# Attention between two mixture-of-experts layers: values projected in token layout for two heads at a time, keys moved behind the fourth score tile, transposes and score tiles issued in pairs

## The chip, the cores and the metric

The kernel runs on one core of a Trainium2 chip. The metric is the device time of one execution in microseconds (us), the median of several runs. In the traces PE is the matrix engine (PEld its weight loads), ACT, DVE and POOL are the scalar, the vector and the GpSimd engine, and SP issues the DMA transfers. Matrix products read on-chip memory (SBUF) and write PSUM banks of 128 partitions x 512 floats.

## What is computed

Input x has 4 batches of 512 tokens with 256 features, 2048 tokens in all. The reference does a half-weighted mixture-of-experts layer, an attention layer and the same mixture-of-experts layer again, each on the layer-normalised x. Only the attention is touched:

```python
q = _mxfp4_matmul(x, wq_codes, wq_scales) + bq      # w = codes * repeat(scales, 32, axis=0)
k = _mxfp4_matmul(x, wk_codes, wk_scales) + bk
v = _mxfp4_matmul(x, wv_codes, wv_scales) + bv      # each 256 -> 16 heads x 128
scores = jnp.einsum('bqhd,bkhd->bhqk', q, k) / jnp.sqrt(jnp.float32(HEAD_DIM))
attn = jax.nn.softmax(scores, axis=-1)
out = jnp.einsum('bhqk,bkhd->bqhd', attn, v).reshape(B, S, NUM_HEADS * HEAD_DIM)
return _mxfp4_matmul(out, wo_codes, wo_scales) + bo
```

## The kernel before, in words

`macaron_layer` runs four stages one after another: `prepare` (weights and constants), `ffn`, `attention`, `ffn`. Between two stages all engines meet at a barrier. The attention's program is written out by hand, one instruction stream for each engine, and semaphores alone tie the streams together. Each engine takes its stream strictly in the order written.

Precision: each product is made of three (`mm3`, L1153 to L1155) of reduced-precision halves: high by high, high by low, low by high. So every operand exists twice. ACT writes the high half out of the PSUM bank, then DVE subtracts it from the same bank and writes the low half (`low`, L1347, and with a bias `low_biased`, L1351). Every intermediate value therefore goes PE, ACT, DVE and back to PE.

The work is cut into 64 units u, one for each head and batch (head outermost). A unit needs:

- queries and keys, head layout (128 features x 512 tokens): six products of 512 columns each, into banks `b_p[0]` and `b_p[1]` (`queries`, `keys`, through `project`)
- values: six products of 512 columns into `b_p[0]` (`values`), copied to `vT` by ACT with the bias, turned back into token layout by four 128x128 transposes into `b_p[1]` (`turn_values`, L1189), then split by ACT (`turned_values`, L1292) and DVE
- four score tiles of 128 queries x 512 keys, three products each, in two banks `b_s` in turn. DVE takes each row's maximum (`maxima`, L1362), ACT the exponential with its row sum (`exps`, L1299)
- four groups of four transposes of the exponentials (`turn_probs`, L1207) into two banks `b_t` in turn, split by ACT (`turned_probs`, L1306) and DVE (L1347) into `prT`
- four times three products of values and turned probabilities into `b_o` (`probs_values`), split into `oT` (`outputs`, ACT L1312)
- the output projection in two halves o = 0 and 1, each six products of 256 columns into the single bank `b_out` (`output`). DVE scales them by the reciprocal row sums and adds them to x (`add`, L1370, two instructions for a half). A half may be written only when the previous half's `add` has finished (semaphore `x_added`).

The program works two units ahead: step u turns the probabilities of u, scores u+1, projects u+2 and puts out u-1 and u-2. Within a step a group of transposes, a score tile and a value product follow each other four times, with one projection or output in each quarter. Steps 0 to 3 and 60 to 63 are written out and the 56 between are seven passes of a loop of eight steps (`schedule`). POOL makes the weights of a head from codes and scales (`weights`: multiply, L1129; high half, L1134; low half, L1136) after SP has loaded 1 MB in eleven transfers (`load`); the loading buffers `raw_c`, `raw_s` are single.

Of the kernel before, what the change touches and what calls it, by code (L numbers as in the profile page):

```python
# [56 lines left out]
def f32(ap):  # L57

    return ap.bitcast(F32)
# [204 lines left out]
def norm_buffers(m):  # L264
    return dict(stats=m.sb("ln_stats", [P, NT, 6]), mean=m.sb("ln_mean", [P, NT]), var=m.sb("ln_var", [P, NT]),
                tmp=m.sb("ln_tmp", [P, NT]), rstd=m.sb("ln_rstd", [P, NT]),
                xn=[m.sb(f"ln_xn{s}", [P, 2, D]) for s in range(2)])
# [783 lines left out]
def attention(nc, c, a, tag):  # L1051
# [4 lines left out]
    with ExitStack() as ctx:  # L1056
# [3 lines left out]
        nb, ns = norm_buffers(m), norm_sems(m)  # L1060
        raw_c = m.sb("raw_c", [P, 4, D])
        raw_s = m.sb("raw_s", [P, 4, D])
        w = [[m.sb(f"w{k}_{s}", [P, 4, D], F32R) for k in range(2)] for s in range(2)]
        qT = [[m.sb(f"qT{k}_{s}", [P, S], F32R) for k in range(2)] for s in range(2)]
        kT = [[m.sb(f"kT{k}_{s}", [P, S], F32R) for k in range(2)] for s in range(2)]
        vT = m.sb("vT", [P, S])
        v = [[m.sb(f"v{k}_{s}", [P, 4, HD], F32R) for k in range(2)] for s in range(2)]
# [12 lines left out]
        sems = ("raw_in w_mul w_hi w_ready bo_added s_done nmax_ready exp_done rinv_ready t_done pt_hi pt_lo pv_done "  # L1080
                "q_done q_hi q_lo k_done k_hi k_lo vT_done vT_sb v_done v_hi v_lo o_done o_hi o_lo out_done x_added passed")
        q = {n: m.sem(n) for n in sems.split()}
        block = ctx.enter_context(nc.Block())
        LOADS = 11

        def late(t, n):

            return not isinstance(t, int) or t >= n

        def schedule(eng, step):  # L1090

            for u in range(4):
                step(u, u)
            with eng.Fori(0, 7) as k:
                for j in range(4, 12):
                    step(8 * k + j, j)
            for u in range(60, U):
                step(u, u)

        def later(u, n):  # L1100

            return not isinstance(u, int) or u + n < U

        @block.sync
        def _(sp):
            def load(h):
                for n, name in enumerate(("wq", "wk", "wv")):
                    sp.dma_start(raw_c[:, n, :].rearrange("p (c f) -> p c f", c=DC),
                                 a[name + "_codes"].rearrange("(c p) f -> p c f", p=P)[:, :, bass.ds(h * HD, HD)]
                                 ).then_inc(q["raw_in"], 16)  # L1110
                    for k in range(DC):
                        rows = a[name + "_scales"][k * (P // BLK):(k + 1) * (P // BLK), bass.ds(h * HD, HD)]
                        sp.dma_start(raw_s[:, n, k * HD:(k + 1) * HD],
                                     rows.unsqueeze(1).broadcast_to([P // BLK, BLK, HD])).then_inc(q["raw_in"], 16)
                sp.dma_start(raw_c[:, 3, :], a["wo_codes"][bass.ds(h * HD, HD), :]).then_inc(q["raw_in"], 16)
                rows = a["wo_scales"][bass.ds(h * (HD // BLK), HD // BLK), :]
                sp.dma_start(raw_s[:, 3, :], rows.unsqueeze(1).broadcast_to([HD // BLK, BLK, D])).then_inc(q["raw_in"], 16)

            load(0)
            with sp.Fori(1, H) as h:  # L1120
                sp.wait_ge(q["w_ready"], h)
                load(h)

        @block.gpsimd
        def _(pool):
            def weights(h, s):

                pool.wait_ge(q["raw_in"], 16 * LOADS * (h + 1))
                pool.tensor_tensor(raw_c[:], raw_c[:], raw_s[:], ALU.mult).then_inc(q["w_mul"], 1)  # L1129
                pool.wait_ge(q["w_mul"], h + 1)  # L1130
                if late(h, 2):
                    pool.wait_ge(q["out_done"], 2 * B * (h - 1))
                apart(pool, q["passed"])
                pool.tensor_copy(w[s][0][:], raw_c[:]).then_inc(q["w_hi"], 1)  # L1134
                pool.wait_ge(q["w_hi"], h + 1)
                pool.tensor_tensor(w[s][1][:], raw_c[:], f32(w[s][0][:]), ALU.subtract).then_inc(q["w_ready"], 1)  # L1136

            norm_pool(pool, c, nb, ns)
            weights(0, 0)
# [4 lines left out]
            weights(1, 1)  # L1144
            with pool.Fori(1, H // 2) as k:
                for s in range(2):
                    weights(2 * k + s, s)

        @block.tensor
        def _(pe):  # L1150
# [6 lines left out]
            def project(bank, n, j):  # L1157

                b0, s = (j % 4) * S, (j // 4) % 2
                for d in range(DC):  # L1160
                    ins = mm3(bank[:], [t[:, n, d * HD:(d + 1) * HD] for t in w[s]], [t[:, d, b0:b0 + S] for t in xT],
                              d == 0, d == DC - 1)
                return ins

            def queries(u, j, hd):
                if j % 4 == 0:
                    pe.wait_ge(q["w_ready"], hd + 1)
                if late(u, 2):
                    pe.wait_ge(q["vT_sb"], u - 1)
                elif u == 1:  # L1170
                    pe.wait_ge(q["q_lo"], 1)
                project(b_p[0], 0, j).then_inc(q["q_done"], 1)

            def keys(u, j):
# [275 lines left out]
```

## Time and profile before

| what | value |
|---|---|
| median of 3 runs | 1410.6 us (1409.77 to 1412.48) |
| the profiled execution's own time | 1409.88 us |
| its span, first to last instruction | 1408.2 us |
| busy in the span: PE, DVE, ACT, POOL | 87%, 61%, 48%, 19% |
| granted PE clock, mean over the span | 0.92 of 2.4 GHz |

Read the span in stages: the first layer to about 248 us, then the attention's layer norm, its products from 277 us, the last addition at 1177 us, and the second layer. All that changes lies between 248 and 1178 us. Shares over the whole span mix these stages, so the rows below are taken from the attention alone.

### The profile page before, as it was taken

How to read it: one execution, taken by the hardware profiler on the slowest of the kernel's cores; microseconds unless marked ns; L12 is line 12 of the kernel's file. 1: busy time of each engine (PE TensorE's matmuls, PEld its weight loads, DVE VectorE, ACT ScalarE, POOL GpSimd, SP SyncE).
4: the chain of work that ended last, by engine and by line, in shares of the span. 5: the costliest groups of instructions: out<-in, count | busy, mean ns of one | idle time of the engine just before them, and what ended most of it. 6: DMA issues, size and time to landing. Idle time of an engine off the chain costs nothing. (4 is left out here: it accounts for less than half of the span.)

```text
span 1408.2 us, 21451 instructions
## 1 busy us (share of the span) xinstructions
PE 1223.6 (87%) x6985; PEld 993.0 (71%) x6985; DVE 855.8 (61%) x2009; ACT 675.0 (48%) x1392; POOL 273.2 (19%) x206
## 2 busy tenths in 40 slices
PE   3787893389999999999999999999999995687883
PEld 2676663267878878788888788888888874576653
DVE  3335556656666666676666666666667665234656
ACT  2222340156565656565655656566665552231440
POOL 2114356420100001001001010010010000123455
PEclk8678896599999999999999999999999997778996
DMA  6801754210101001001001011000010005701855
GB/s 241 303 1 34 208 192 181 53 37 1 31 1 31 27 2 30 21 9 30 9 21 30 0 30 29 1 30 17 13 30 0 0 1 196 237 0 34 250 198 193
DMA packets 107986, 96.86 MB, mean 69 GB/s; under 512 B 42672, under 2 KB 97696, under 8 KB 107936
## 3 DMA queue, kind: packets, MB, share of 16 engines
q1 hardware_dynamic: 100736, 70.00, 16.9%
q10 hardware_dynamic: 4128, 16.78, 2.9%
q0 software_dynamic: 3072, 9.44, 2.0%
q8 instruction: 28, 0.46, 0.1%
q14 instruction: 22, 0.18, 0.0%
HBM read 67.89 MB, written 28.31 MB: 68 GB/s over the span
## 5 line engine op out<-in xcount | busy, mean ns | idle before, releaser
L1347 DVE TENSOR_TENSOR at_prT<-at_b_t,at_prT 128x512 fp32r<-128x512 f32 x256 | 177.1, 692 | 238.8 <-ACT at_prT L1306 232.2
L1299 ACT ACTIVATE at_pr<-at_b_s,at_nmax 128x512 f32<-128x512 f32 x256 | 176.4, 689 | 207.4 <-DVE at_junk L1362 200.1
L1306 ACT ACTIVATE at_prT<-at_b_t 128x512 fp32r<-128x512 f32 x256 | 153.4, 599 | 142.4 <-PE at_b_t L1207 142.4
L1362 DVE TENSOR_SCALAR_CACHE_REDUCE at_junk<-at_b_s 128x512 bf16<-128x512 f32 x256 | 174.3, 681 | 1.2 <-PE at_b_s L1155 1.2
L1207 PE MATMUL at_b_t<-keep_ident,at_pr 128*128 128x128 f32 x1024 | 157.0, 276 | 11.7 <-ACT at_pr L1299 8.9
L1207 PEld LDWEIGHTS at_b_t<-keep_ident,at_pr 128*128 128x128 f32 x1024 | 120.1, 140 | 56.7 <-ACT at_pr L1299 34.8
L1153 PE MATMUL at_b_p<-at_xT,at_w 128*128 128x512 f32 x384 | 151.8, 395 | 1.8 <-DVE at_xT L306 1.5
L1155 PE MATMUL at_b_p<-at_xT,at_w 128*128 128x512 f32 x384 | 152.2, 396 | 0.0
L1154 PE MATMUL at_b_p<-at_xT,at_w 128*128 128x512 f32 x384 | 151.7, 395 | 0.0
L1153 PE MATMUL at_b_s<-at_kT,at_qT 128*128 128x512 f32 x256 | 121.6, 475 | 1.4 <-ACT at_pr L1299 1.4
L1370 DVE SCALAR_TENSOR_TENSOR keep_x<-at_b_out,at_rinv,keep_x 128x256 f32<-128x256 f32 x256 | 111.3, 476 | 2.3 <-PE at_b_out L1155 2.3
L1134 POOL CAST at_w<-at_raw_c 128x1024 fp32r<-128x1024 f32 x16 | 16.8, 1052 | 491.8 <-PE at_b_out L1155 491.4
L1153 PE MATMUL at_b_o<-at_prT,at_v 128*128 128x512 f32 x256 | 105.8, 413 | 1.9 <-DVE at_prT L1347 1.7
L1155 PE MATMUL at_b_s<-at_kT,at_qT 128*128 128x512 f32 x256 | 101.2, 395 | 0.0
L1155 PE MATMUL at_b_o<-at_prT,at_v 128*128 128x512 f32 x256 | 100.9, 394 | 0.0
L1154 PE MATMUL at_b_s<-at_kT,at_qT 128*128 128x512 f32 x256 | 100.3, 392 | 0.0
L1154 PE MATMUL at_b_o<-at_prT,at_v 128*128 128x512 f32 x256 | 100.1, 391 | 0.0
L1155 PEld LDWEIGHTS at_b_p<-at_xT,at_w 128*128 128x128 f32 x384 | 72.6, 189 | 16.5
L1153 PEld LDWEIGHTS at_b_p<-at_xT,at_w 128*128 128x128 f32 x384 | 72.8, 189 | 16.0 <-DVE at_xT L306 1.9
L1129 POOL TENSOR_TENSOR at_raw_c<-at_raw_c,at_raw_s 128x1024 f32<-128x1024 f32 x16 | 38.4, 2402 | 230.4 <-DMA at_raw_s<-in_wo_scales 230.4
L1154 PEld LDWEIGHTS at_b_p<-at_xT,at_w 128*128 128x128 f32 x384 | 72.7, 189 | 14.3
L439 PE MATMUL f_tb<-keep_dw,f_hT 128*128 128x256 f32 x128 | 41.0, 320 | 40.9 <-POOL f_hT L947 40.9
(187 smaller groups left out, 2645.7 us busy)
## 6 DMA issues: line engine op xcount, KB each, us to landing
zrows<-keep_zero ACTq DMA_DIRECT2D x2, 8192.0 KB, 26.4
f_raw<-zrows SPq DMA_DIRECT2D x32, 512.0 KB, 5.4
f_raw<-in_gate_w SPq DMA_DIRECT2D x32, 256.0 KB
f_raw<-in_up_w SPq DMA_DIRECT2D x32, 256.0 KB
f_raw<-in_down_w SPq DMA_DIRECT2D x64, 128.0 KB
rows<-f_xn SPq DMA_DIRECT2D x8, 512.0 KB, 5.2
keep_x<-in_x SPq DMA_DIRECT2D x1, 2048.0 KB, 12.2
at_raw_c<-in_wq_codes SPq DMA_DIRECT2D x16, 128.0 KB
```

The costliest lines, as they stand in the source:

```text
L439: pe.matmul(out, lhs[0], rhs[0], start=first, stop=False)
L1129: pool.tensor_tensor(raw_c[:], raw_c[:], raw_s[:], ALU.mult).then_inc(q["w_mul"], 1)
L1134: pool.tensor_copy(w[s][0][:], raw_c[:]).then_inc(q["w_hi"], 1)
L1153: pe.matmul(out, lhs[0], rhs[0], start=first, stop=False)
L1154: pe.matmul(out, lhs[0], rhs[1], start=False, stop=False)
L1155: return pe.matmul(out, lhs[1], rhs[0], start=False, stop=last)
L1207: ins = pe.transpose(b_t[kb % 2][:, i * P:(i + 1) * P], pr[j % 2][:, i, kb * P:(kb + 1) * P], c["ident"][:])
L1299: act.activation(pr[j % 2][:, i, :], b_s[i % 2][:], ACT.Exp, bias=nmax[:, j % 2, i:i + 1], scale=SCALE, accum_out=rsum[:, j % 2, i:i + 1]) ...
L1306: act.activation(prT[kb % 2][0][:], b_t[kb % 2][:], ACT.Copy).then_inc(q["pt_hi"], 1)
L1347: dve.tensor_tensor(dst, bank, f32(hi), ALU.subtract).then_inc(q[done], 1)
L1362: dve.tensor_scalar(junk[i % 2][:], b_s[i % 2][:], -SCALE, None, ALU.mult, ALU.min, accum_out=nmax[:, j % 2, i:i + 1]).then_inc(q["nmax_re ...
L1370: ins = dve.scalar_tensor_tensor(out=xs, in0=b_out[:, t * D:(t + 1) * D], scalar=rinv[:, j % 4, i:i + 1], in1=xs, op0=ALU.mult, op1=ALU.add)
```

## The change

Pairs of heads. A unit is now one of two heads of a pair, with u ordered by pair, then batch, then head. Weights are loaded and made for two heads: `load_qk` and `load_vo`, 1 MB in six transfers each, are followed by one `weights` call each. The buffers `raw_c`, `raw_s` are still single, so `load_vo` waits for the first call. `w` holds eight slices. The value bias comes as a row, by a transfer of its own into `bvb`.

Values in token layout. Tokens are the stationary operand and the weights of two heads (256 columns) the moving one, so nothing needs turning: a unit makes half of the tokens for both heads.

```diff
-            def values(u, j):
-                pe.wait_ge(q["q_lo"], u + 2 if later(u, 1) else U)
-                project(b_p[0], 2, j).then_inc(q["vT_done"], 1)
-            def turn_values(u):
...
-                    ins = pe.transpose(b_p[1][:, t * P:(t + 1) * P], vT[:, t * P:(t + 1) * P], c["ident"][:])
+            def values(n):
+                pe.wait_ge(q["q_lo"], n + 1)
+                for t in range(2):
+                    t0 = batch_of(n) * S + (2 * (n % 2) + t) * P
+                    for d in range(DC):
+                        ins = mm3(b_p[0][:, t * D:(t + 1) * D], [z[:, d, t0:t0 + P] for z in xT],
+                                  [z[:, 4 + d, :] for z in w[pair_of(n) % 2]], d == 0, d == DC - 1)
                 ins.then_inc(q["v_done"], 1)
```

DVE adds the bias out of the bank into SBUF (`vs`), ACT rounds that to the high half, and POOL instead of DVE makes the low half. DVE's and POOL's function:

```diff
+            def values(n):
...
+                dve.tensor_tensor(vs[n % 2][:], b_p[0][:].rearrange("p (t f) -> p t f", t=2),
+                                  bvb[pair_of(n) % 2][:].unsqueeze(1).broadcast_to([P, 2, 2 * HD]), ALU.add
+                                  ).then_inc(q["v_sum"], 1)
...
+            def values(n):
+                pool.wait_ge(q["v_hi"], n + 1)
...
+                pool.tensor_tensor(lo, vs[half][:].rearrange("p t f -> p (t f)"), f32(hi), ALU.subtract).then_inc(q["v_lo"], 1)
```

The order of a step on PE, now written out for all 64 steps without a loop:

```diff
-                for i in range(4):
-                    turn_probs(u, j, i)
-                    if later(u, 1):
-                        scores(u + 1, j + 1, i)
-                    if i > 0:
-                        probs_values(u, j, i - 1)
...
+                for half in range(2):
+                    for i in (2 * half, 2 * half + 1):
+                        turn_probs(u, i)
+                    for i in (2 * half, 2 * half + 1):
+                        if u + 1 < U:
+                            scores(u + 1, i)
+                    if half == 0:
+                        if u >= 2:
+                            output(u - 2, 1)
+                        if u + 2 < U:
+                            queries(u + 2)
+                        probs_values(u, 0)
+                        probs_values(u, 1)
+                        if u >= 1:
+                            output(u - 1, 0)
+                        if u + 2 < U:
+                            values(u + 2)
+                    else:
+                        if u + 2 < U:
+                            keys(u + 2)
+                        probs_values(u, 2)
+                        probs_values(u, 3)
```

On PE, the place where the first output half of u-1 is issued (`b_out` with `oT`; `b_p` is a projection, `b_o` the value product, `b_t` the transposes). Before, it stood behind the value projection and ahead of the last transposes:

```order
L1155 MATMUL at_b_p<-at_xT,at_w_0 128x512
L1223 REGISTER_ALU
L1153 MATMUL at_b_out<-at_w_1,at_oT_0 128x256
L1154 MATMUL at_b_out<-at_w_1,at_oT_0 128x256
L1155 MATMUL at_b_out<-at_w_1,at_oT_0 128x256
L1153 MATMUL at_b_out<-at_w_1,at_oT_0 128x256
L1154 MATMUL at_b_out<-at_w_1,at_oT_0 128x256
L1155 MATMUL at_b_out<-at_w_1,at_oT_0 128x256
L1207 MATMUL at_b_t<-keep_ident,at_pr 128x128 x4
```

Now it stands right behind the second value product of the step, and the value projection and the next eight transposes follow it:

```order
L1171 MATMUL at_b_o<-at_prT_1,at_v_1 128x512
L1172 MATMUL at_b_o<-at_prT_1,at_v_1 128x512
L1173 MATMUL at_b_o<-at_prT_1,at_v_1 128x512
L1171 MATMUL at_b_out<-at_w_1,at_oT_1 128x256
L1172 MATMUL at_b_out<-at_w_1,at_oT_1 128x256
L1173 MATMUL at_b_out<-at_w_1,at_oT_1 128x256
L1171 MATMUL at_b_out<-at_w_1,at_oT_1 128x256
L1172 MATMUL at_b_out<-at_w_1,at_oT_1 128x256
L1173 MATMUL at_b_out<-at_w_1,at_oT_1 128x256
L1171 MATMUL at_b_p<-at_w_1,at_xT 128x256
```

On DVE, a step from the low half of `oT` on, before (`at_prT` is the low half of a turned tile, `at_junk` a row maximum, `keep_x` the additions to x):

```order
L1347 TENSOR_TENSOR at_oT_1<-at_b_o,at_oT_1 128x512
L1347 TENSOR_TENSOR at_prT_0<-at_b_t,at_prT_0 128x512
L1361 ISA
L1362 TENSOR_SCALAR at_junk,at_nmax<-at_b_s 128x512
L1388 RECIPROCAL at_rinv<-at_rsum 128x4
L1347 TENSOR_TENSOR at_v_0<-at_b_p,at_v_0 128x512
L1347 TENSOR_TENSOR at_prT_1<-at_b_t,at_prT_1 128x512
L1361 REGISTER_ALU
L1362 TENSOR_SCALAR at_junk,at_nmax<-at_b_s 128x512
L1350 REGISTER_ALU
L1351 SCALAR_TENSOR_TENSOR at_qT_0<-at_b_p,keep_bq,at_qT_0 128x512
```

and now:

```order
L1353 TENSOR_TENSOR at_oT_1<-at_b_o,at_oT_1 128x512
L1353 TENSOR_TENSOR at_prT_0<-at_b_t,at_prT_0 128x512
L1376 TENSOR_SCALAR at_junk,at_nmax<-at_b_s 128x512
L1411 RECIPROCAL at_rinv<-at_rsum 128x4
L1353 TENSOR_TENSOR at_prT_1<-at_b_t,at_prT_1 128x512
L1376 TENSOR_SCALAR at_junk,at_nmax<-at_b_s 128x512
L1358 SCALAR_TENSOR_TENSOR at_qT_0<-at_b_p,keep_bq,at_qT_0 128x512
L1384 SCALAR_TENSOR_TENSOR keep_x<-at_b_out,at_rinv,keep_x 128x256 x2
L1353 TENSOR_TENSOR at_prT_0<-at_b_t,at_prT_0 128x512
L1376 TENSOR_SCALAR at_junk,at_nmax<-at_b_s 128x512
L1384 SCALAR_TENSOR_TENSOR keep_x<-at_b_out,at_rinv,keep_x 128x256 x2
L1376 TENSOR_SCALAR at_junk,at_nmax<-at_b_s 128x512
```

The subtraction for the values has left; the rest of the first half stands as it stood, and in the second half the last maximum has moved ahead of the last low half. ACT now, from the high half of `oT` on (`at_pr` is an exponential):

```order
L1323 ACTIVATE at_oT_1<-at_b_o 128x512
L1317 ACTIVATE at_prT_0<-at_b_t 128x512
L1302 ACTIVATE at_v_1<-at_vs 128x512
L1310 ACTIVATE at_pr,at_rsum<-at_b_s,at_nmax 128x512
L1317 ACTIVATE at_prT_1<-at_b_t 128x512
L1288 ACTIVATE at_qT_0<-at_b_p,keep_bq 128x512
L1310 ACTIVATE at_pr,at_rsum<-at_b_s,at_nmax 128x512
L1317 ACTIVATE at_prT_0<-at_b_t 128x512
L1310 ACTIVATE at_pr,at_rsum<-at_b_s,at_nmax 128x512
L1317 ACTIVATE at_prT_1<-at_b_t 128x512
L1310 ACTIVATE at_pr,at_rsum<-at_b_s,at_nmax 128x512
L1295 ACTIVATE at_kT_0<-at_b_p,keep_bk 128x512
```

Before, the same list held the copy of the keys behind the third high half and `vT` behind the fourth. The turned tiles and exponentials still alternate one by one, on ACT and on DVE, while PE now issues them two by two.

## Rows read from the trace of the kernel before

**Rows 1.** Busy time by stretch; columns: stretch, length, PE, PEld, DVE, ACT, POOL, clock, DMA, GB/s.

```profile
320.00:1120.00 800.00, 790.72 (x4274) 645.33 (x4274) 545.80 (x1213) 481.33 (x983) 79.58 (x41) 1.00 0.07 17
```

**Rows 2.** Timeline of ACT: the high half of oT, once in each step.

```profile
680.29 0.60 ACT L1312 ACTIVATE at_oT<-at_b_o 128x512 fp32r<-128x512 f32 x1
...
694.22 0.60 ACT L1312 ACTIVATE at_oT<-at_b_o 128x512 fp32r<-128x512 f32 x1
...
708.06 0.60 ACT L1312 ACTIVATE at_oT<-at_b_o 128x512 fp32r<-128x512 f32 x1
```

**Rows 3.** Timeline of all engines, from a step's last transposes to the next step's first.

```profile
718.50 0.60 PE L1207 MATMUL at_b_t<-keep_ident,at_pr 128*128 128x128 f32 x4
...
719.13 0.60 ACT L1306 ACTIVATE at_prT<-at_b_t 128x512 fp32r<-128x512 f32 x1 [1.18 <-PE at_b_t L1207]
...
719.77 0.69 DVE L1347 TENSOR_TENSOR at_prT<-at_b_t,at_prT 128x512 fp32r<-128x512 f32 x1 [1.96 <-ACT at_prT L1306]
...
720.38 0.68 DVE L1362 TENSOR_SCALAR_CACHE_REDUCE at_junk<-at_b_s 128x512 bf16<-128x512 f32 x1
...
721.10 0.69 ACT L1299 ACTIVATE at_pr<-at_b_s,at_nmax 128x512 f32<-128x512 f32 x1 [0.79 <-DVE at_junk L1362]
...
721.38 0.40 PE L1155 MATMUL at_b_o<-at_prT,at_v 128*128 128x512 f32 x1
...
721.93 0.66 PE L1207 MATMUL at_b_t<-keep_ident,at_pr 128*128 128x128 f32 x4 [0.15 <-ACT at_pr L1299]
```

**Rows 4.** Timeline of PE: six output products, six projection products, four transposes, a score product.

```profile
709.27 0.28 PE L1153 MATMUL at_b_out<-at_w,at_oT 128*128 128x256 f32 x1
...
709.99 0.39 PE L1153 MATMUL at_b_p<-at_xT,at_w 128*128 128x512 f32 x1
...
711.37 0.60 PE L1207 MATMUL at_b_t<-keep_ident,at_pr 128*128 128x128 f32 x4
711.73 0.48 PE L1153 MATMUL at_b_s<-at_kT,at_qT 128*128 128x512 f32 x1
```

**Rows 5.** The page's costliest groups: the exponentials on ACT.

```profile
L1299 ACT ACTIVATE at_pr<-at_b_s,at_nmax 128x512 f32<-128x512 f32 x256 | 176.4, 689 | 207.4 <-DVE at_junk L1362 200.1
```

**Rows 6.** Timeline of DVE: the queries' low half, then the additions to x.

```profile
713.86 0.74 DVE L1351 SCALAR_TENSOR_TENSOR at_qT<-at_b_p,keep_bq,at_qT 128x512 fp32r<-128x512 f32 x1
714.52 0.87 DVE L1370 SCALAR_TENSOR_TENSOR keep_x<-at_b_out,at_rinv,keep_x 128x256 f32<-128x256 f32 x2
```

**Rows 7.** Timeline near the attention's start: a product that PE had to wait for.

```profile
282.97 0.75 DVE L1351 SCALAR_TENSOR_TENSOR at_kT<-at_b_p,keep_bk,at_kT 128x512 fp32r<-128x512 f32 x1 [1.67 <-ACT at_kT L1277]
...
283.78 0.50 PE L1153 MATMUL at_b_p<-at_xT,at_w 128*128 128x512 f32 x1 [0.27 <-DVE at_kT L1351]
```

**Rows 8.** Instruction groups of ACT and POOL, shapes kept apart: nearest to the new instructions.

```profile
L653 ACT ACTIVATE f_hT<-f_hid 128x512 fp32r<-128x512 f32 x32 | 20.2, 630 | 85.7 <-DVE f_hid L785 80.0 <-PE f_tb L441 5.6
...
L947 POOL TENSOR_TENSOR f_hT<-f_hid,f_hT 128x512 fp32r<-128x512 f32 x32 | 40.9, 1278 | 151.8 <-ACT f_hT L653 151.6
```

**Rows 9.** Timeline: DVE taking a maximum while POOL multiplies weights.

```profile
715.86 2.41 POOL L1129 TENSOR_TENSOR at_raw_c<-at_raw_c,at_raw_s 128x1024 f32<-128x1024 f32 x1 [15.85 <-DMA at_raw_s<-in_wo_scales]
...
716.45 0.68 DVE L1362 TENSOR_SCALAR_CACHE_REDUCE at_junk<-at_b_s 128x512 bf16<-128x512 f32 x1
```

**Rows 10.** Timeline of the start: first load, POOL's first and last weight instruction, first product.

```profile
248.60 0.38 SPq L1108 DMA_DIRECT2D at_raw_c<-in_wq_codes  x1
...
264.32 2.36 POOL L1129 TENSOR_TENSOR at_raw_c<-at_raw_c,at_raw_s 128x1024 f32<-128x1024 f32 x1 [5.53 <-DMA at_raw_s<-in_wo_scales]
...
268.12 2.34 POOL L1136 TENSOR_TENSOR at_w<-at_raw_c,at_w 128x1024 fp32r<-128x1024 f32 x1
...
276.78 0.79 PE L1153 MATMUL at_b_p<-at_xT,at_w 128*128 128x512 f32 x1 [1.51 <-DVE at_xT L306]
```

**Rows 11.** Busy time by stretch, columns as in rows 1: layer norm's transposes; first scores.

```profile
260.00:276.00 16.00, 8.19 (x32) 5.47 (x30) 12.97 (x20) 4.77 (x8) 8.38 (x4) 0.50 0.15 38
290.00:294.00 4.00, 1.66 (x6) 0.99 (x6) 2.42 (x8) 2.82 (x8) 2.34 (x1) 1.00 0.07 21
```

More of the change, by code:

```diff
@@ L1082, in attention @@
         q = {n: m.sem(n) for n in sems.split()}
+        bv_in = [m.sem(f"bv_in{s}") for s in range(2)]
         block = ctx.enter_context(nc.Block())
[L1084 to L1098, printed above, removed]
@@ L1143, in _ @@
                                ALU.add).then_inc(q["bo_added"], 1)
[L1144 to L1147, printed above, removed]
+            for n in range(U):
+                values(n)
+                if n % (2 * B) in (3, 4) and pair_of(n) + 1 < PAIRS:
+                    weights(pair_of(n) + 1, n % (2 * B) - 3)
         @block.tensor
@@ L1253, in _ @@
             for u in range(2):
-                queries(u, u, 0)
-                keys(u, u)
-            values(0, 0)
-            turn_values(0)
+                queries(u)
+                keys(u)
+                values(u)
             for i in range(4):
-                scores(0, 0, i)
-            schedule(pe, step)
-            output(U - 2, U - 2, 1)
+                scores(0, i)
+            for u in range(U):
+                for half in range(2):
[20 more added lines that the diff above has]
+                        probs_values(u, 3)
@@ L1311, in outputs @@
                     act.wait_ge(q["out_done"], 2 * (u - 1))
-                act.activation(oT[j % 2][0][:], b_o[:], ACT.Copy).then_inc(q["o_hi"], 1)
-            def step(u, j):
-                if late(u, 1):
-                    outputs(u - 1, j + 7)
+                act.activation(oT[u % 2][0][:], b_o[:], ACT.Copy).then_inc(q["o_hi"], 1)
+            norm_scalar(act, nb, ns, xT)
+            for u in range(2):
+                queries(u)
+                keys(u)
+                if u == 1:
+                    values(0)
@@ L1326, in step @@
[L1326 to L1340 removed]
+                    if i == 0 and u + 1 < U:
+                        values(u + 1)
@@ L1342, in _ @@
+                    if i == 1 and u + 2 < U:
+                        queries(u + 2)
+                    if u + 1 < U:
+                        exps(u + 1, i)
+                    if i == 3 and u + 2 < U:
+                        keys(u + 2)
+            outputs(U - 1)
         @block.vector
```

342 lines of the change are left out of this document (169 added, 173 removed).

## Prediction

> **What bounds the kernel now.** I read the busy times by stretch first. Between 320 and 1120 us PE is busy 790.7 of 800 us at a granted clock of 1.00 (2.4 GHz), DVE 545.8, ACT 481.3, POOL 79.6 [rows 1]. The ends of PE's instructions are modelled, so I went on to the timeline and took starts. The copy of oT comes once a step: steps of 13.93 and 13.84 us, the first holding a pass of the loop's branch [rows 2]. Inside a step PE issues six 512-column products in 1.38 us (0.23 each), six of 256 columns in 0.72 (0.12 each), four transposes in 0.36, and the first product behind transposes shows 0.48 in place of 0.39, 0.09 more [rows 4]. A step has 42 products of 512 columns, 12 of 256, and five groups of four transposes: 9.66 + 1.44 + 1.80 + 5 x 0.09 = 13.35 us. The other 0.49 is waiting; the largest piece lies ahead of the first transposes, from 721.38 + 0.23 to 721.93, 0.32 us [rows 3]. So PE's issue bounds the step, and the others' chains are covered.
>
> Such a chain can be priced link by link, which the change makes necessary. From the start of four transposes to ACT's copy 0.63 us, hence 0.27 from the end of PE's issue; copy to DVE's low half 0.64; low half to DVE's next instruction 0.61; maximum to exponential 0.72 [rows 3]; exponential to ACT's next instruction 0.69 [rows 5]; queries' low half to the additions 0.66, the two additions 0.87 [rows 6]; DVE's end to PE 0.06, after which a product that had to wait shows 0.50 in place of 0.39, 0.11 more [rows 7].
>
> **The change, part by part.**
>
> *PE's own work* falls. Out go four transposes and six 512-column products for the values, in come twelve of 256 columns: 1.44 against 1.38 + 0.36 + 0.09. Four groups of transposes now form two runs, so two first products pay 0.09 instead of four. The step's own work: 36 x 0.23 + 24 x 0.12 + 4 x 0.36 + 2 x 0.09 = 8.28 + 2.88 + 1.44 + 0.18 = 12.78 us, 0.57 less.
>
> *The order* no longer covers the chains. PE asks for two turned tiles and two score tiles at once, while ACT and DVE still take them in turn: the second tile's high half stands behind the first exponential, and that behind the first maximum. Take zero where PE ends a step's last value product and starts eight transposes. Chain of the first half: oT's high half starts at 0.27, its low half at 0.91, the first tile's low half at 1.52, first maximum 2.13, exponential 2.85, second tile's high half 3.54, its low half 4.18, second maximum 4.79, queries' low half 5.40 (its bank is done at about 4.3 and the high half is ACT's next), additions of unit u-2 at 6.06, ended and seen by PE at 6.06 + 0.87 + 0.06 = 6.99. PE meanwhile: eight transposes 0.72, two score tiles to 2.19, second output half of u-2 to 2.91, queries to 4.29, value products to 5.67. The second tile's low half is ready at 4.18 + 0.69 + 0.06 = 4.93, just in time for the second value product at 4.98. Then PE wants the first output half of u-1, and its single bank waits for those additions: **1.32 us from 5.67 to 6.99**. Behind it in PE's queue stand the value projection and the next transposes, so everything slides: output 0.72 + 0.11 to 7.82, values to 9.26.
>
> Second half: transposes start at 9.26; +0.63 high half, +0.64 low half, +0.61 third maximum, +0.72 exponential, +0.69 fourth tile's high half, +0.64 its low half at 13.19, +0.75 seen by PE at 13.94. PE had ended transposes, scores (2.19), keys (1.38) and one value product (0.69) at 13.52: **0.42 wait**. Product 0.69 + 0.11: the next step begins at 14.74. All links from 0.27 on lie in one line, so this is the step: **14.74 against 13.84, 0.90 longer**. Check on PE: 12.78 + 1.32 + 0.42 + 2 x 0.11 = 14.74.
>
> *New instructions.* ACT's copy of values from SBUF: 0.63 by its nearest row, in a gap of ACT between 1.3 and 2.85. DVE's addition of the bias takes the place of a subtraction of the same shape and stands after the step's last low half, beside PE's wait. POOL's 64 subtractions: 1.28 each [rows 8]; they are needed by the value products a third of a step later or more. If that cover went, the third value product would wait. DVE took a maximum in 0.68 beside a POOL multiply [rows 9], so I add nothing for the two running together. The queries' new wait for the bias addition ends before the step begins (13.80 + 0.69 in the step before), 3 us ahead of need. The missing loop passes: seven of about 0.09 [rows 2], under 1 us, and not on the new path; I take nothing.
>
> *Weights.* SP's thirteen transfers of a pair and POOL's two calls are spread over eight steps. The first call follows the subtraction for a pair's fourth unit and ends some 9 us into that step; the second load (15.7 us by rows 10, from 248.60 to 264.32) and the second call (6.1) follow, so all is ready about 31 us after the step began. The next pair's queries come four steps (59 us) after it. Covered; if it were not, the queries would wait, and all of PE behind them.
>
> *Start.* PE now waits for both loads. Before: first transfer 248.60, multiply 264.32, weights ready 268.12 + 2.34 = 270.46, first product 276.78, held by the layer norm [rows 10]. Two loads of 15.7 and two calls of 6.1 in line: 248.6 + 43.6 = 292.2, 15 later; with loads that shrink as their transfers do, 6 of 11 (8.6 us), and POOL free at about 258.8: 258.8 + 6.1 + 8.6 + 6.1 = 279.6, 3 later. I take the middle, 9. The last two units and outputs: 1 us, between 0 and 3.
>
> **Sum.** 62 full steps x 0.90 = 56, start 9, end 1: 66 us over the profiled execution's 1409.9, 1476. That execution lies 0.7 below the median of the runs shown, too little to correct for. A measurement of this kernel tells changes of about 0.2% (2.8 us) from none.
>
> **A rule that speaks against the change.** In the layer norm PE did nothing but transposes and weight loads, busy 8.2 of 16 us, at a granted 0.50 (1.2 GHz); from 290 to 294, busy with score products for only 1.66 of 4 us and else waiting, it kept 1.00 [rows 11]. The Trainium skill, page "TensorE: Matmul & The Clock Gate", section "PE-mode transpose", says that transposes do not count as activity for the clock as products do. The first row agrees. The change puts eight of them in a row and adds a wait of 1.3 us in a step. It is the last rival below; the second row speaks against it.
>
> **Rivals.**
>
> 1. *The additions come in time* (faster). Decided in one place: they must be seen by PE at 5.67 instead of 6.99. If hops are that much shorter, only the 0.42 wait is left: 12.78 + 0.42 + 0.11 = 13.31, 0.53 less, 62 x 0.53 = 33 less, +10 for start and end: 1387. With no wait at all 12.78, 1.06 less: 1354. For it: PE is 99% busy and loses 0.57 of work. Against it: ten links measured one by one would have to lose a fifth of their time. 7%.
> 2. *The chain is longer still.* Twenty links with 0.015 more each (one more wait instruction ahead of every maximum, POOL's traffic, straight code in place of a loop) give 15.04 a step, 62 x 1.20 = 74, +10: 1494. 9%.
> 3. *Nothing visible*: the chain overlaps by chance with what PE loses, a step of 13.68 and the start eat each other: 1410. 2%.
> 4. *The clock falls to its lower level* in each step: PE's own 12.78 would at most double, +11.7 x 62: up to 2137. 2%.
>
> **How the numbers follow.** Forecast 80%: 1476; its own range is 62 x 0.1 for the links and 6 for the start either way, 1464 to 1489. Wider for links read once: 1452 to 1502, which takes in rival 2 and leaves out the others. Faster 0.08 (rival 1 and a little), same 0.02, slower 0.90.
>
> **What would show it.** Right: steps of 14.6 to 14.9; PE idle ahead of `b_out` 1.2 to 1.4 us in each step, ended by DVE's addition; some 0.4 ahead of the fourth value product, ended by DVE's low half of `prT`; no wait ahead of the first transposes; the first product between 280 and 292. PE's share in mid attention falls from 99% to about 87%. Wrong: a step under 13.84, or PE's waits ended elsewhere (POOL's `v`, a load), or the clock under 1.00 in mid attention.

## Result and profile after

The changed kernel takes 1468.36 us (median of 8 runs, 1467.0 to 1470.9), the kernel before 1410.48 us in the same comparison (8 runs, 1407.88 to 1412.48): ratio 1.0411, 95% interval 1.0399 to 1.0424. The forecast was 1476, range 1452 to 1502. It is slower by the mechanism that was priced, and the time lies 7.6 us below the sum.

The profiled execution of the changed kernel took 1470.33 us (span 1468.6). ACT's copy of oT gives the steps, as in [rows 2]; the lines are the first copy, two copies in mid attention that lie two steps apart, and the 63rd:

```profile
316.27 0.60 ACT L1323 ACTIVATE at_oT<-at_b_o 128x512 fp32r<-128x512 f32 x1 [0.54 <-PE at_b_o L1173]
...
711.73 0.60 ACT L1323 ACTIVATE at_oT<-at_b_o 128x512 fp32r<-128x512 f32 x1 [0.29 <-PE at_b_o L1173]
...
741.11 0.60 ACT L1323 ACTIVATE at_oT<-at_b_o 128x512 fp32r<-128x512 f32 x1 [0.30 <-PE at_b_o L1173]
...
1223.77 0.60 ACT L1323 ACTIVATE at_oT<-at_b_o 128x512 fp32r<-128x512 f32 x1 [0.87 <-PE at_b_o L1173]
```

Two steps take 741.11 - 711.73 = 29.38, so one takes 14.69 us (13.84 before). From the first copy to the 63rd are 907.5 us, against 855.9 in the trace of before (306.84 to 1162.77): 51.6 of the 60.4 us that lie between the two profiled executions. The rest is the first copy's later start (9.4) less 0.6 at the end.

PE's waits in the changed kernel (between 350 and 1150 us; engine, tile, line, what ended the wait, us in total, times, longest), and the stretch that answers to [rows 1]:

```profile
PE at_b_out L1171 <- DVE keep_x L1384: 60.8, 55, 1.2
PE at_b_o L1171 <- DVE at_prT L1353: 1.7, 11, 0.2
```

```profile
320.00:1120.00 800.00, 732.61 (x4144) 607.68 (x4143) 510.88 (x1142) 410.19 (x869) 151.09 (x96) 1.00 0.06 19
```

In the list of waits one stands in every step. The second, ahead of the fourth value product, is listed in 11 of the 55 steps only, because most of it lies under the modelled end of the product before. Each engine is busy for less of the stretch than before, except POOL with its new low halves. That fits a chain of dependent instructions but doesn't prove one, since a step has also lost work. The timeline of one step shows the chain:

```profile
726.22 1.04 PE L1219 MATMUL at_b_t<-keep_ident,at_pr 128*128 128x128 f32 x8
726.41 0.60 ACT L1323 ACTIVATE at_oT<-at_b_o 128x512 fp32r<-128x512 f32 x1 [0.29 <-PE at_b_o L1173]
...
727.05 0.69 DVE L1353 TENSOR_TENSOR at_oT<-at_b_o,at_oT 128x512 fp32r<-128x512 f32 x1
...
727.65 0.68 DVE L1353 TENSOR_TENSOR at_prT<-at_b_t,at_prT 128x512 fp32r<-128x512 f32 x1
...
728.25 0.68 DVE L1376 TENSOR_SCALAR_CACHE_REDUCE at_junk<-at_b_s 128x512 bf16<-128x512 f32 x1
...
729.06 0.69 ACT L1310 ACTIVATE at_pr<-at_b_s,at_nmax 128x512 f32<-128x512 f32 x1 [1.04 <-DVE at_rinv L1411]
...
729.74 0.59 ACT L1317 ACTIVATE at_prT<-at_b_t 128x512 fp32r<-128x512 f32 x1
...
730.36 0.69 DVE L1353 TENSOR_TENSOR at_prT<-at_b_t,at_prT 128x512 fp32r<-128x512 f32 x1 [1.32 <-ACT at_prT L1317]
...
730.96 0.68 DVE L1376 TENSOR_SCALAR_CACHE_REDUCE at_junk<-at_b_s 128x512 bf16<-128x512 f32 x1
...
731.57 0.75 DVE L1358 SCALAR_TENSOR_TENSOR at_qT<-at_b_p,keep_bq,at_qT 128x512 fp32r<-128x512 f32 x1
...
731.74 0.40 PE L1173 MATMUL at_b_o<-at_prT,at_v 128*128 128x512 f32 x1
732.23 0.87 DVE L1384 SCALAR_TENSOR_TENSOR keep_x<-at_b_out,at_rinv,keep_x 128x256 f32<-128x256 f32 x2
...
733.25 0.36 PE L1171 MATMUL at_b_out<-at_w,at_oT 128*128 128x256 f32 x1 [1.11 <-DVE keep_x L1384]
733.44 0.28 PE L1172 MATMUL at_b_out<-at_w,at_oT 128*128 128x256 f32 x1
```

Read the starts from 726.22 as zero and set them against the forecast's chain. oT's halves 0.19 and 0.83 (0.27, 0.91), the first low half 1.43 (1.52), first maximum 2.03 (2.13), exponential 2.84 (2.85), second high half 3.52 (3.54), its low half 4.14 (4.18), second maximum 4.74 (4.79), the queries' low half 5.35 (5.40), additions 6.01 (6.06), output on PE 7.03 (6.99). The last value product was issued at 731.74 and done with issue at 731.97, so PE waits 1.28 us (forecast 1.32). The bracket says 1.11 because it counts from the modelled end of that product, 0.17 later. In the second half of a step the fourth value product waits too:

```profile
711.53 1.03 PE L1219 MATMUL at_b_t<-keep_ident,at_pr 128*128 128x128 f32 x8
...
724.67 0.69 DVE L1353 TENSOR_TENSOR at_prT<-at_b_t,at_prT 128x512 fp32r<-128x512 f32 x1
...
724.89 0.40 PE L1173 MATMUL at_b_o<-at_prT,at_v 128*128 128x512 f32 x1
...
725.42 0.50 PE L1171 MATMUL at_b_o<-at_prT,at_v 128*128 128x512 f32 x1
...
725.99 0.39 PE L1173 MATMUL at_b_o<-at_prT,at_v 128*128 128x512 f32 x1
...
726.22 1.04 PE L1219 MATMUL at_b_t<-keep_ident,at_pr 128*128 128x128 f32 x8
```

The step began at 711.53. From 725.12 to 725.42, 0.30 us (forecast 0.42). Nothing stands ahead of the eight transposes: 726.22 is 725.99 + 0.23.

### The profile page after: what moved, and what is told of

Its sections match the earlier page's. It is cut to its first block and busy times, and to the rows that moved or that the text cites. A ratio compares the mean times of both kernels' runs of the same rounds, so it can differ in the third digit from the quotient of the medians.

```text
span 1468.6 us, 20214 instructions
## 1 busy us (share of the span) xinstructions
PE 1205.4 (82%) x7113; PEld 988.9 (67%) x7113; DVE 853.5 (58%) x2009; ACT 625.5 (43%) x1328; POOL 355.1 (24%) x270
## 5 line engine op out<-in xcount | busy, mean ns | idle before, releaser
L1153 POOL TENSOR_TENSOR at_v<-at_vs,at_v 128x512 fp32r<-128x512 f32 x64 | 82.8, 1295 | 733.6 <-ACT at_v L1302 733.6
L1171 PE MATMUL at_b_out<-at_w,at_oT 128*128 128x256 f32 x256 | 77.1, 301 | 69.4 <-DVE keep_x L1384 69.4
L1219 PE MATMUL at_b_t<-keep_ident,at_pr 128*128 128x128 f32 x1024 | 132.6, 272 | 1.6 <-ACT at_pr L1310 1.6
L1171 PE MATMUL at_b_o<-at_prT,at_v 128*128 128x512 f32 x256 | 108.2, 423 | 13.4 <-DVE at_prT L1353 6.9
L1171 PEld LDWEIGHTS at_b_out<-at_w,at_oT 128*128 128x128 f32 x256 | 48.5, 189 | 97.5 <-issue 92.0
L1171 PE MATMUL at_b_s<-at_kT,at_qT 128*128 128x512 f32 x256 | 110.9, 433 | 0.9 <-ACT at_pr L1310 0.9
L1171 PE MATMUL at_b_p<-at_xT,at_w 128*128 128x512 f32 x256 | 101.8, 398 | 7.9 <-POOL at_w L1147 7.1
L1173 PE MATMUL at_b_p<-at_xT,at_w 128*128 128x512 f32 x256 | 102.3, 400 | 0.0
L1172 PE MATMUL at_b_p<-at_xT,at_w 128*128 128x512 f32 x256 | 101.6, 397 | 0.0
L1173 PE MATMUL at_b_o<-at_prT,at_v 128*128 128x512 f32 x256 | 101.5, 396 | 0.0
L1172 PE MATMUL at_b_o<-at_prT,at_v 128*128 128x512 f32 x256 | 100.8, 394 | 0.0
L1173 PE MATMUL at_b_s<-at_kT,at_qT 128*128 128x512 f32 x256 | 100.7, 394 | 0.0
L1172 PE MATMUL at_b_s<-at_kT,at_qT 128*128 128x512 f32 x256 | 100.4, 392 | 0.0
L1171 PEld LDWEIGHTS at_b_o<-at_prT,at_v 128*128 128x128 f32 x256 | 47.9, 187 | 55.0 <-DVE at_prT L1353 43.3
L947 POOL TENSOR_TENSOR f_hT<-f_hid,f_hT 128x512 fp32r<-128x512 f32 x32 | 40.9, 1278 | 154.8 <-ACT f_hT L653 154.6
L785 DVE TENSOR_TENSOR f_hid<-f_up,f_sil 128x512 f32<-128x512 f32 x32 | 21.9, 684 | 91.6 <-ACT f_sil L647 90.3
```

Of the source, the lines that this page charges most:

```text
L785: dve.tensor_tensor(hid[n % 2][:], up[n % 2][:], sil[n % 2][:], ALU.mult).then_inc(q["hid_ready"], 1)
L947: pool.tensor_tensor(hT[1][:, n % SM, :], hid[n % 2][:], f32(hT[0][:, n % SM, :]), ALU.subtract).then_inc(q["hlo_done"], 1)
L1153: pool.tensor_tensor(lo, vs[half][:].rearrange("p t f -> p (t f)"), f32(hi), ALU.subtract).then_inc(q["v_lo"], 1)
L1171: pe.matmul(out, lhs[0], rhs[0], start=first, stop=False)
L1172: pe.matmul(out, lhs[0], rhs[1], start=False, stop=False)
L1173: return pe.matmul(out, lhs[1], rhs[0], start=False, stop=last)
```

## Experiments

Theory: the step is the serial chain through ACT and DVE, and PE's two waits are where it shows. Rivals: PE's own work in the new order sets the step and the wait is only slack; the token layout costs the time; the longer straight code costs it. Each run was compared with the kernel before on the same chip (medians there 1410.2 to 1411.1). A step is the distance of two copies of oT in mid attention.

**Additions earlier.**

```diff
                             dve.wait_ge(q["bo_added"], 1)
+                        if u >= 2:
+                            add(u - 2, 1)
                     if i == 1:
                         if u + 2 < U:
                             low_biased(qT, b_p[0], "q", "bq", u + 2)
-                        if u >= 2:
-                            add(u - 2, 1)
```

> Only VectorE's order changes: the two additions of unit u-2's second half go from behind the second tile's low half, the second maximum and the queries' low half to right behind the reciprocals. Chain theory: TensorE's wait ahead of unit u-1's first output products (1.28 us in each step of the changed kernel) was ended by these additions, so it goes, TensorE has no long wait left in a step, a step takes about 13.35 us in place of 14.69, and the time is 1468.4 - 1.34 x 61 = about 1386 us, faster than both kernels. Rival, that the wait is only where TensorE's slack shows and the step is set elsewhere (for one by the fourth value product's wait): the wait moves to another place and the time stays within 10 us of 1468. Rival, that TensorE's own work takes 14.4 us or more in the new order: step 14.4 or more, time 1450 or more.

Measured: 1386.14 us (5 runs), ratio to before 0.9819 (0.9801 to 0.9836); steps of 13.32 us. Moving two instructions by three places took 82 us off the changed kernel. On DVE the additions now follow the reciprocals, and on PE the output follows the value product at its usual 0.23 us:

```profile
678.92 0.17 DVE L1411 RECIPROCAL at_rinv<-at_rsum 128x4 f32<-128x4 f32 x1
679.46 0.88 DVE L1384 SCALAR_TENSOR_TENSOR keep_x<-at_b_out,at_rinv,keep_x 128x256 f32<-128x256 f32 x2 [0.36 <-PE at_b_out L1173]
```

```profile
681.81 0.40 PE L1173 MATMUL at_b_o<-at_prT,at_v 128*128 128x512 f32 x1
682.04 0.28 PE L1171 MATMUL at_b_out<-at_w,at_oT 128*128 128x256 f32 x1
...
688.29 0.40 PE L1173 MATMUL at_b_o<-at_prT,at_v 128*128 128x512 f32 x1
688.83 0.50 PE L1171 MATMUL at_b_o<-at_prT,at_v 128*128 128x512 f32 x1
```

What is left is the fourth value product's wait, 688.52 to 688.83, 0.31 us.

**More work for PE, in the wait's shadow.**

```diff
                 h = u % 2
+                if kb == 0:
+                    mm3(b_o[:], [t[:, kb, h * HD:(h + 1) * HD] for t in v[(u // 2) % 2]], [t[:] for t in prT[kb % 2]],
+                        True, True)
```

> The first value product of each unit is issued twice (three matmuls of 512 columns more, about 0.69 us of TensorE in each step, ahead of the wait for b_out; the second starts its bank anew, so the result stays). Chain theory: TensorE has 1.28 us of waiting behind it and the step is set by ScalarE's and VectorE's chain, so the wait shrinks to about 0.6 us, a step stays at 14.7 us, and the time stays within 6 us of 1468. Rival, that TensorE's own work sets the step: 0.69 x 64 = 44 us more, about 1512.

Measured: 1469.01 us (5 runs), steps of 14.69: 0.69 us more of PE's work in each of 64 steps cost nothing. The wait took it up (last product 701.00 + 0.23, output 701.82, so 0.59 in place of 1.28). PE's own work does not set the step.

**More work for DVE, on the chain.**

```diff
+                    if i == 1:
+                        dve.wait_ge(q["pt_hi"], 4 * u + 2)
+                        dve.tensor_tensor(junk[0][:], b_t[1][:], f32(prT[1][0][:]), ALU.subtract)
                     low(prT[i % 2][0][:], b_t[i % 2][:], prT[i % 2][1][:], "pt_hi", 4 * u + i + 1, "pt_lo")
```

> VectorE does the low half of the second turned tile twice in each unit (one subtraction of 128x512 more into a scrap tile, 0.61 us by the distance of the low half and the maximum behind it; nothing waits for it). Chain theory: the instruction lies on the chain high half, low half, maximum, low half of the queries, additions, wait, so that a step grows by its whole 0.61 us to about 15.3 and the time by 38 us to about 1506, although VectorE is busy for 76 percent of the stretch. Rival, that VectorE's order isn't on the path: within 6 us of 1468.

Measured: 1507.69 us (5 runs), steps of 15.28, 0.59 more, although DVE is busy for 521.8 of the 800 us from 320 on, two thirds and not the 76 percent of the expectation. One instruction counts in full by its place in the queue.

**The layout alone**, with the orders of before (core of the diff):

```diff
+                for i in range(4):
+                    turn_probs(u, i)
+                    if u + 1 < U:
+                        scores(u + 1, i)
+                    if i > 0:
+                        probs_values(u, i - 1)
...
+                    if i == 1 and u + 2 < U:
+                        keys(u + 2)
+                    if i == 2 and u + 2 < U:
+                        values(u + 2)
+                    if i == 2 and u >= 1:
+                        output(u - 1, 0)
+                probs_values(u, 3)
```

> The values in token layout and the weights in pairs of heads stay, but transposes and score tiles go back to alternate as before the change, with the keys ahead of the third scores and the values ahead of the first output products, and with ScalarE's and VectorE's order of before. Chain theory: TensorE's own work is some 12.8 us a step; the additions come in time, but the values' sum and the keys' low half stand ahead of the last low half and the last maximum on VectorE, so that TensorE waits about 0.7 us ahead of a unit's first transposes and some 0.4 elsewhere: a step of 13.9 us, and 1468.4 - 0.8 x 61 = about 1420 us, near the kernel before. Rival, that the layout itself costs the time (the sum over 512 elements on VectorE, GpSimd's low half): no gain, 1460 or more. Rival, that pairing alone costs the time and the layout gains its full half microsecond and the waits: below 1395.

Measured: 1417.76 us (6 runs), ratio 1.0044 (1.0028 to 1.0061); steps of 13.89. The number came as expected, the reason only in part. The timeline of this run:

```profile
698.29 0.69 DVE L1362 TENSOR_TENSOR at_vs<-at_b_p,at_bvb 128x512 f32<-128x512 f32 x1 [0.22 <-PE at_b_p L1173]
...
698.80 0.60 PE L1219 MATMUL at_b_t<-keep_ident,at_pr 128*128 128x128 f32 x4
...
700.07 0.69 DVE L1348 TENSOR_TENSOR at_prT<-at_b_t,at_prT 128x512 fp32r<-128x512 f32 x1 [1.09 <-ACT at_prT L1312]
...
701.39 0.39 PE L1173 MATMUL at_b_o<-at_prT,at_v 128*128 128x512 f32 x1
701.40 0.69 ACT L1305 ACTIVATE at_pr<-at_b_s,at_nmax 128x512 f32<-128x512 f32 x1 [1.37 <-DVE at_junk L1371]
...
702.24 0.66 PE L1219 MATMUL at_b_t<-keep_ident,at_pr 128*128 128x128 f32 x4 [0.45 <-ACT at_pr L1305]
```

The sum of the values does not delay the low half: DVE sat idle for 1.09 us before it. From the fourth transposes to the next first ones the chain takes 702.24 - 698.80 = 3.44 us, as before (718.50 to 721.93 in [rows 3]), and PE has only a score tile and two value products behind them, less by the transposes of the values. Counted from issue, PE waits 0.62 us there (701.39 + 0.23 to 702.24), where it was 0.32 before. The layout's gain goes into this wait and a shorter one ahead of the fourth value product. The 7 us over the kernel before come mostly from the start: the first copy of oT is 7.1 us later, and from there to the 63rd are 857.8 us against 855.9.

**Values in that tail.** Against the run with the layout alone:

```diff
-                    if i == 2 and u + 2 < U:
+                    if i == 3 and u + 2 < U:
                         values(u + 2)
...
-                        values(u + 2)
                     if i == 3 and u >= 1:
                         add(u - 1, 0)
+                    if i == 3 and u + 2 < U:
+                        values(u + 2)
```

> As the run with the layout alone, with the value projection of unit u+2 moved from ahead of the first output products to between the third and the fourth value product, and its sum on VectorE to the unit's end, behind the additions. Chain theory: nothing but the low half and the maximum stands then ahead of what the first transposes wait for, the wait of 0.45 us that the trace of the layout-only run shows there goes, and so do the gaps behind it: TensorE is the bound, a step of 12.9 us in place of 13.90, and 1417.8 - 1.0 x 61 = about 1357 us. Rival, that the layout's gain is lost for another reason than VectorE's order (memory traffic, GpSimd's part of 1.3 us a unit coming late): a wait ahead of value products on GpSimd's low half, step 13.5 or more, 1395 or more.

Measured: 1359.36 us (5 runs), ratio 0.9637 (0.9625 to 0.9649); steps of 12.93 and no wait of PE in them. PE's work from the fourth transposes to the next first ones now takes 3.96 us, more than the chain's 3.44. The sum moved on DVE too, but DVE had been idle ahead of the low half, so its order was not what made PE wait, as the expectation had it:

```profile
696.98 0.60 PE L1219 MATMUL at_b_t<-keep_ident,at_pr 128*128 128x128 f32 x4
...
700.94 0.60 PE L1219 MATMUL at_b_t<-keep_ident,at_pr 128*128 128x128 f32 x4
```

**Pairs on every engine** (ACT and DVE in the same manner as PE; DVE's part and what moved on PE):

```diff
                         probs_values(u, 0)
-                        probs_values(u, 1)
+                        if u + 2 < U:
+                            keys(u + 2)
                         if u >= 1:
                             output(u - 1, 0)
-                        if u + 2 < U:
-                            values(u + 2)
+                        probs_values(u, 1)
                     else:
                         if u + 2 < U:
-                            keys(u + 2)
+                            values(u + 2)
...
+                    for i in (2 * half, 2 * half + 1):
+                        low(prT[i % 2][0][:], b_t[i % 2][:], prT[i % 2][1][:], "pt_hi", 4 * u + i + 1, "pt_lo")
+                    for i in (2 * half, 2 * half + 1):
+                        if u + 1 < U:
+                            maxima(u + 1, i)
```

> The changed kernel with pairs on every engine: ScalarE takes two turned tiles and then two exponentials, VectorE two low halves and then two maxima, the two additions of unit u-2 stand ahead of the queries' low half, the keys go behind the first value product, and the values ahead of the third. Chain theory: both halves of what a pair of value products needs are started before the exponentials and maxima that nothing waits for so soon, so both waits of the changed kernel go (b_out 1.28 us, fourth value product 0.30 us) and TensorE is the bound at 12.7 to 12.8 us a step: 1468.4 - 1.9 x 61 = about 1350 us. Rival, that pairing makes a chain in itself, since the exponentials then come later and with them the next scores, whose bank they free: the wait moves ahead of the third scores or the next unit's transposes and the step stays at 13.3 or more, 1385 or more.

Measured: 1361.09 us (5 runs), ratio 0.9642 (0.963 to 0.9655). The waits went, but the steps take 12.97 and not 12.75, so the expected 1350 missed by 11 us. PE has no gap left, so 12.97 is its own work with pairs, and the timelines say where 12.78 was too small. Here with pairs, then the run before with fours (transposes, and the first two score products):

```profile
683.47 1.04 PE L1219 MATMUL at_b_t<-keep_ident,at_pr 128*128 128x128 f32 x8
684.26 0.48 PE L1171 MATMUL at_b_s<-at_kT,at_qT 128*128 128x512 f32 x1
684.58 0.40 PE L1172 MATMUL at_b_s<-at_kT,at_qT 128*128 128x512 f32 x1
```

```profile
684.04 0.60 PE L1219 MATMUL at_b_t<-keep_ident,at_pr 128*128 128x128 f32 x4
684.40 0.48 PE L1171 MATMUL at_b_s<-at_kT,at_qT 128*128 128x512 f32 x1
684.72 0.39 PE L1172 MATMUL at_b_s<-at_kT,at_qT 128*128 128x512 f32 x1
```

Eight transposes take 0.79 us, four take 0.36, and the first product behind each run shows 0.09 more: 0.88 against 2 x 0.45 = 0.90. Single transposes start 0.109 us apart in both traces, within eight as within four; only the last of a run is followed after 0.03 us by the product. So a run's end gains about what the product behind it loses, and pairs save nothing that shows on PE.

**The loop written out**, in the kernel before:

```diff
-            for u in range(4):
-                step(u, u)
-            with eng.Fori(0, 7) as k:
-                for j in range(4, 12):
-                    step(8 * k + j, j)
-            for u in range(60, U):
-                step(u, u)
+            for u in range(U):
+                step(u, u)
```

> The kernel before with its loop over units written out, as the changed kernel has it (64 steps in place of 4 steps, a loop of seven times eight, and 4 steps); nothing else. If the change's other side effect, three times the instructions to fetch, costs or saves time, the time differs from 1411 by more than 4 us; the chain theory, which gives it nothing, expects 1407 to 1414.

Measured: 1409.99 us (12 runs), ratio 0.9998 (0.9989 to 1.0008). Straight code as a cause is ruled out.

**The start**, on the run with pairs everywhere, and the same edit on the run with the values in the tail:

```diff
                 if u % (2 * B) == 0:
-                    pe.wait_ge(q["w_ready"], 2 * pair_of(u) + 2)
+                    pe.wait_ge(q["w_ready"], 2 * pair_of(u) + 1)
...
                 pe.wait_ge(q["q_lo"], n + 1)
+                if n % (2 * B) == 0:
+                    pe.wait_ge(q["w_ready"], 2 * pair_of(n) + 2)
```

> The run with pairs everywhere, with one wait split: the queries of a pair's first unit wait for the first half of its weights alone (queries and keys), and the values for the second half (values and output). It bears on the start, where the changed kernel's first product came 5.1 us later after the attention's first load than before. Theory: the first queries and keys then start at about 17 us less than before after that load, TensorE's projections of the first units run beside GpSimd's second half of the weights, and the first step begins 3 to 6 us earlier: 3 to 6 us less than the run with pairs everywhere. Rival, that the values set the start anyway: within 1.5 us of it.

> The run with the values late, with the start's wait split as in the run with pairs and an earlier start: a pair's first queries wait for the first half of its weights, its first values for the second half. The start was worth 4.9 us between medians there (1361.1 to 1356.2), the steps are untouched: 1359.4 - 4 = about 1355 us, the fastest version. Rival, that the split gain was scatter between runs: 1358 to 1361.

Measured: 1356.17 us (5 runs), ratio 0.9621 (0.9606 to 0.9636), and 1354.14 us (5 runs), ratio 0.9593 (0.958 to 0.9606): 4.9 and 5.2 us less between medians. With pairs the runs overlap a little (1353.0 to 1360.3 us, against 1358.6 to 1361.7 without the edit), in the other case they don't. The second is the fastest version, 4.1% faster than before and 7.8% faster than the changed kernel. In the traces with pairs, the first copy of oT comes at 308.33 in place of 313.48. PE's first products run under POOL's second half of the weights:

```profile
277.82 0.79 PE L1171 MATMUL at_b_p<-at_xT,at_w 128*128 128x512 f32 x1 [1.51 <-DVE at_xT L306]
...
283.65 0.36 PE L1171 MATMUL at_b_p<-at_w,at_xT 128*128 128x256 f32 x1 [0.38 <-POOL at_w L1147]
```

**Pairs undone on PE alone**, ACT and DVE as changed:

```diff
+                for i in range(4):
+                    turn_probs(u, i)
+                    if u + 1 < U:
+                        scores(u + 1, i)
...
+                    elif i < 3:
+                        probs_values(u, i - 1)
...
+                if u + 2 < U:
+                    keys(u + 2)
+                probs_values(u, 2)
+                probs_values(u, 3)
```

> The changed kernel with TensorE's order alone taken out of pairs: four transposes and then one score tile, a value product behind each of the second and third, the output, the values and the keys at their places of the changed kernel (behind the third scores and behind the fourth). ScalarE's and VectorE's orders stay as changed. Chain theory: TensorE then has work between the first tile's transposes and the second's, and it asks for the second tile only after it, so the additions that it waits for at b_out come 1.1 us less late: a wait of about 0.2 to 0.5 us there and of about 0.1 ahead of the first scores (keys' low half), a step of 13.5 to 13.7 us and 1468.4 - 1.1 x 61 = about 1400 us. Rival, that the pairing isn't what costs, but the late keys and the sum of the values on VectorE, which both kernels share: step 14.4 or more, 1450 or more.

Measured: 1397.96 us (4 runs), ratio 0.9909 (0.9894 to 0.9924); steps of 13.57. PE has the third tile's transposes and scores (1.14 us) ahead of the output, and of its wait there 700.98 - 700.45 = 0.53 us is left:

```profile
700.22 0.40 PE L1173 MATMUL at_b_o<-at_prT,at_v 128*128 128x512 f32 x1
700.98 0.36 PE L1171 MATMUL at_b_out<-at_w,at_oT 128*128 128x256 f32 x1 [0.35 <-DVE keep_x L1382]
```

So PE's pairs alone, with the other engines' orders as they are, cost 1.12 us a step: some 0.75 by the b_out wait, and 0.30 + 0.11 at the fourth value product.

## Why the prediction was right, and where its terms were off

*The chain sets the step.* Shown: filler on PE cost nothing, filler on DVE cost itself in full, and the additions three places earlier gave 82 us back. The step was forecast at 14.74 and is 14.69. Rival 1 had given the price of additions in time, 13.31 us and 1387; the run that made them come in time took 13.32 and 1386.

*The b_out wait* was 1.28 for 1.32, ended by the instruction named. The Trainium skill, page "Perfetto Trace Analysis", section "Optimization Strategy", says that a gap which repeats on the engine that should be saturated can mean too few buffers for the next tile. This gap does stand ahead of the single bank `b_out`, but the run with the additions moved closed it with the same one bank, so the order was enough. No run tried a second bank. Three terms behind the 1.32 were off and nearly cancel: the additions start 0.05 early (6.01 for 6.06), from their end (732.23 + 0.87) to the product are 0.15 us and not 0.06, and PE reaches the wait at 5.75 and not at 5.67.

*The fourth value product's wait*, forecast 0.42, is 0.30. Counted from the step's start at 711.53, PE arrives 0.07 later (13.59 for 13.52, see the next point) and the tile is ready 0.05 earlier (13.89 for 13.94). The product that had waited cost 0.11 more here (725.42 to 725.76 less 0.23), as forecast; the one of 256 columns at `b_out` cost 0.07.

*PE's own work* was mis-sized, and this is the term that failed: "Four groups of transposes now form two runs, so two first products pay 0.09 instead of four", with four transposes at 0.36 each time. It gave 12.78; with no wait in the way it is 12.97 in pairs and 12.93 in fours. Of the 0.19 about 0.14 is transposes: two runs of eight take 2 x (0.79 + 0.09) = 1.76, where the sum had 4 x 0.36 + 2 x 0.09 = 1.62. Four transposes show 0.36 only because the last is followed after 0.03 us instead of 0.109. Two runs in place of four meet this short end twice less, so they lose there what they save on first products. 36 products at 0.232 in place of 0.23 add some 0.07 (721.88 to 724.89 us: thirteen in 3.01). In the changed kernel it cost nothing: the chain sets the step, and a PE that arrives later only waits less. Its step of 14.69 less the waits of 1.28 and 0.30 and the 0.18 behind them leaves 12.93 for PE's own work, 0.15 over the forecast.

*The start* was forecast at 9 (3 to 15). Counted from the attention's first load, the first product came 5.1 us later (33.3 against 28.2); the first copy of oT came 9.4 us later, of which 2.85 arose in the stage ahead (first load at 251.45, not 248.60), so the change's own part is 6.6. That the first copy's 9.4 falls on the forecast's 9 is luck: the first loads of the variants with this start lie between 249.0 and 251.7. For the change's own part the middle of the bounds was too far: the second load took 11.2 us after the first half was made, and POOL was free only at 261.6:

```profile
261.63 2.33 POOL L1141 TENSOR_TENSOR at_raw_c<-at_raw_c,at_raw_s 128x1024 f32<-128x1024 f32 x1
...
278.71 2.34 POOL L1141 TENSOR_TENSOR at_raw_c<-at_raw_c,at_raw_s 128x1024 f32<-128x1024 f32 x1 [11.23 <-DMA at_raw_s<-in_wo_scales]
...
282.23 2.34 POOL L1147 TENSOR_TENSOR at_w<-at_raw_c,at_w 128x1024 fp32r<-128x1024 f32 x1
```

```profile
284.72 0.77 PE L1171 MATMUL at_b_p<-at_xT,at_w 128*128 128x512 f32 x1 [7.07 <-POOL at_w L1147]
```

*The sum's 7.6 us too much*: 4.4 in the steps, 1.6 at the end, 2.0 by which the profiled execution lies above the median, less 0.4 at the start.

*PE's share* was forecast at about 87% and reads 91.6%. The waits are near the forecast; part of the difference is that the view counts a product's modelled tail of some 0.17 us as busy, which hides that much of each wait, and part that PE's own work is larger.

*The clock* kept 1.00 between 320 and 1120 us, with eight transposes in a row and the wait in every step; rival 4 did not occur. The Trainium skill's rule on transposes in "TensorE: Matmul & The Clock Gate", section "PE-mode transpose", agrees with the layer norm's transposes at a granted 0.50 [rows 11]. That row does not single them out, since the products right behind them ran at 0.50 too (277 to 281.6 us, PE busy throughout), and no run here has such a stretch of transposes alone inside the steps.

## What to carry to other kernels

Pairing instructions on one engine while the engines that feed it still alternate can turn covered hops into a serial chain (1.12 us a step here); follow one buffer's whole loop (here `b_out`, from its product to its addition to the next product) before reordering, and add up the links. What a layout saves on the bound engine is lost if the saved work was the cover of a chain, so look for the place in the step with too little work behind it and put the new work there. Here a filler on each of two engines told in two runs whose order set the time.

## What was not expected of the hardware

Eight 128-column transposes in a row took 0.79 us to the next product, more than twice the 0.36 of four, so a longer run of them bought next to nothing, 0.88 against 0.90 us with the slow product behind. The steady spacing is 0.109 us in both. A cost read from a run's start to the next instruction holds for that length of run alone.

And the first products of the attention ran at the lower clock. In the run with pairs and the earlier start, between 277 and 283 us, with PE busy for 5.17 of 6 us on twelve products, the granted clock was 0.50 (1.2 GHz), and their spacing was 0.43 us where it is 0.23 in the steps. The windows view (columns as in [rows 1]) of that stretch:

```profile
277.00:283.00 6.00, 5.17 (x12) 3.80 (x12) 1.44 (x2) 0.73 (x2) 5.28 (x3) 0.50 0.00 0
```

In that run they stand beside POOL's second half of the weights, but POOL is not what spaces them. In the kernel before, where POOL adds a bias from 273.52 for 8.95 us, the products are 0.43 apart too (starts at 277.38, 277.80, 278.23), at a granted 0.50 between 277.0 and 281.6, and 0.23 apart from 281.97 on, at 1.00. In the changed kernel products of 512 columns 0.43 apart and, from 290.58 on, of 256 columns 0.12 apart, as in the steps, stand under one and the same POOL instruction (284.53, 8.96 us).
